# Cross-attention logits from a product of query and key weights kept in DRAM, in a one-core decoder kernel

**Trace summary.** One profiled execution on the slowest core, in us unless ns is written; L12 is line 12 of the kernel. 1 busy time (PEld: TensorE's weight loads), 2 busy tenths in 40 slices (PEclk: granted clock), 3 DMA queues, 4 the chain that ended last, 5 costly groups with the idle time before them and its releaser, 6 DMA issues. The chain is left out here.

```text
span 3844.0 us, 80864 instructions
## 1 busy us (share of the span) xinstructions
PE 3675.0 (96%) x32204; PEld 3370.0 (88%) x32204; DVE 3261.0 (85%) x5419; ACT 2933.0 (76%) x4723; POOL 976.1 (25%) x1100
## 2 busy tenths in 40 slices
PE   5779999999999999999999999999999999999977
PEld 4669999999989999899999999999999899999954
DVE  7778989889888989888898889898898889885447
ACT  4558888888888888888888878888888888786621
POOL 1222232223222222222222222322222222220000
PEclk7769999999999999999999999999999999999979
DMA  6568877878777787778777878778787777772000
GB/s 154 109 113 161 165 151 148 164 147 159 155 147 154 156 155 154 152 155 156 153 150 156 157 145 165 149 149 163 148 161 157 150 154 150 145 140 45 10 26 19
DMA packets 209190, 533.26 MB, mean 139 GB/s; under 512 B 25392, under 2 KB 62768, under 8 KB 208816
## 3 DMA queue, kind: packets, MB, share of 16 engines
q0 software_dynamic: 151776, 432.06, 62.5%
q1 hardware_dynamic: 57040, 96.04, 7.8%
HBM read 94.96 MB, written 1.05 MB: 25 GB/s over the span
## 5 line engine op out<-in xcount | busy, mean ns | idle before, releaser
L407 POOL DMA_DIRECT2D sums<-relu x1024 | 904.6, 941 | 2427.4 <-DVE relu L923 1755.9
L795 ACT ACTIVATE probT<-banks 128x512 f32<-128x512 f32 (+1 forms) x2048 | 937.9, 513 | 550.8 <-PE banks L448 547.3
L600 PE MATMUL banks<-ctxT,qk_sb 128*128 128x400 f32 (+1 forms) x6144 | 1250.6, 352 | 4.2 <-DVE nmA L1118 3.5
L600 PEld LDWEIGHTS banks<-ctxT,qk_sb 128*128 128x128 f32 x6144 | 1091.1, 189 | 7.5 <-DVE nmA L1118 4.7
L448 PE MATMUL banks<-ident,prob 128*128 128x128 f32 (+1 forms) x6848 | 944.1, 276 | 58.0 <-ACT sums L770 50.0
L918 DVE SCALAR_TENSOR_TENSOR sums<-relu,slope,sums 128x1601 f32<-128x1601 f32 x497 | 935.3, 1882 | 43.8 <-ACT relu L748 43.5
L448 PEld LDWEIGHTS banks<-ident,prob 128*128 128x128 f32 (+1 forms) x6848 | 784.4, 142 | 194.0 <-issue 87.4
L784 ACT ACTIVATE prob<-prob,nm 128x1601 f32<-128x1601 f32 x512 | 838.6, 1638 | 88.2 <-DVE nm L1118 82.6
L1118 DVE CUSTOM_DVE_ANT_0 prob<-banks,sums 128x1200 f32<-128x1200 f32 x512 | 719.2, 1405 | 197.6 <-PE banks L600 108.8
L748 ACT ACTIVATE relu<-dist,neg_knot 128x1601 f32<-128x1601 f32 x512 | 838.0, 1637 | 31.3 <-DVE sums L918 20.8
L635 PE MATMUL banks<-probT,value 128*64 128x128 f32 (+1 forms) x13312 | 784.1, 275 | 24.2 <-DVE xcur L1075 24.2
(11 more groups left out here) (150 smaller groups left out, 2177.8 us busy)
## 6 DMA issues: line engine op xcount, KB each, us to landing
sums<-relu POOLq DMA_DIRECT2D x512, 400.5 KB, 5.7
sums<-relu POOLq DMA_DIRECT2D x512, 400.0 KB, 4.2
dist<-in_fside SPq DMA_DIRECT2D x16, 1601.0 KB, 9.3
wpair<-in_wpair SPq DMA_DIRECT2D x128, 192.0 KB, 3.8
maskb<-in_mask SPq DMA_DIRECT2D x16, 800.5 KB, 7.4
ctxT_in<-in_ctxT SPq DMA_DIRECT2D x16, 800.5 KB, 6.0
wo<-in_wo SPq DMA_DIRECT2D x256, 32.0 KB, 3.2
sums<-maskb POOLq DMA_DIRECT2D x15, 400.5 KB, 4.6
```

The costliest lines, as they stand in the source:

```text
L407: nc.gpsimd.dma_start(sums[:, parity, BY_DMA, lo:hi], buf[:, lo:hi], accum_op=ALU.add).then_inc(added[i], 16)
L600: last = mat(psum[:, 3 * c + i, 0:z - a], qk_sb[:, parity, qp, k % 2, (k // 2) * P:(k // 2 + 1) * P].bitcast(F32R), ctxT[:, s % 2, cp, a:z ...
L795: last = fun(probT[0:m, (u - 1) % 2, ts[0]:ts[-1] + 1, :], psum[0:m, 4 + g % 2, 0:len(ts) * P].rearrange("p (t q) -> p t q", q=P), ACT.Copy)
```

**Starting point.**

| | before |
|---|---|
| median of three runs | 3847.93 us |
| profiled execution, its own time | 3845.82 us |
| its span | 3844.0 us |
| granted TensorE clock, mean | 0.971 |
| TensorE busy | 3675.0 us (96%) |
| VectorE busy | 3261.0 us (85%) |
| ScalarE busy | 2933.0 us (76%) |
| GpSimd busy | 976.1 us (25%) |
| DMA moved | 533.26 MB, mean 139 GB/s |

**Reference program.**

```python
def _attention(x, src, dist, bias, Wq, Wk, Wv, Wo, Wth, bth, Wto, bto):
    q = jnp.einsum('bfd,dnh->bfnh', x, Wq) * H ** (-0.5)
    k = jnp.einsum('btd,dnh->btnh', src, Wk)
    v = jnp.einsum('btd,dnh->btnh', src, Wv)
    hbias = jax.nn.relu(dist[..., None] @ Wth + bth)
    qs_bias = (hbias @ Wto + bto)[..., 0]
    logits = jnp.einsum('btnh,bfnh->bnft', k, q) + bias + qs_bias[:, None]
    w = jax.nn.softmax(logits, axis=-1)
    out = jnp.einsum('bnft,btnh->bfnh', w, v)
    return jnp.einsum('bfnh,nhd->bfd', out, Wo)
for i in range(4):
    x = x + _attention(_norm(x), ctx, fside, mask, Wq[i], Wk[i], Wv[i], Wo[i], ...)
    x = x + relu(_norm(x) @ Wf1[i] + bf1[i]) @ Wf2[i] + bf2[i]
```

**Modification.** For each of 32 pairs (4 layers x 8), the product of Wq and Wk is made once for each head (contraction over its 64 dimensions), two pairs in each of the 16 self-attention groups. The raw weights are loaded 256 KB at a time, the products go through PSUM banks 4 and 5, are scaled on ScalarE and stored to DRAM, and the load of a pair's weights takes them from there, with Wv as a transfer of its own. QK of a pair is then two products of 256 columns from the normed, transposed input; the Q product, its copy and q_sb are gone. In self-attention the four heads' twelve transposes fill banks 4, 5 and 6 with three copies of 512 columns, and stand ahead of the next group's scores.

```diff
-    if G < GROUPS - 1:
-        slots[0].append(("Q", G + 1))
...
-        q_sb = sb("q_sb", [P, 2, S])
+
+        product = sb("product", [P, 4, P])
...
+        products = nc.dram_tensor("products", (L * PAIRS, P, 2, P), F32).ap()
...
+        wqk = flatV[:, 2304:3328].rearrange("p (i r a c) -> p i r a c", i=2, r=2, a=2)
...
-                    sp.dma_start(wpair[:, p % 2], d["wpair"][weights_row(G + 2)]).then_inc(w_ld[p % 2], 16)
+                    sp.dma_start(wpair[:, p % 2, 0:2], products[weights_row(G + 2)]).then_inc(w_ld[p % 2], 16)
+                    sp.dma_start(wpair[:, p % 2, 2], d["wv"][weights_row(G + 2)]).then_inc(w_ld[p % 2], 16)
...
-            for b in range(1, B):
-                sp.wait_ge(sa_qkv, FT * b)
-                sp.dma_start(sa_xT, d["xT"][b]).then_inc(xT_ld, 16)
+            def store_products(i):
+                sp.wait_ge(product_copied, i + 1)
+                sp.dma_start(products[2 * i:2 * i + 2].rearrange("r p a c -> p r a c"),
+                             product[:].rearrange("p (r a) c -> p r a c", r=2)).then_inc(product_st, 16)
+
+            for i in range(CHUNKS):
+                if i % SG == 0 and i // SG < B - 1:
+                    sp.wait_ge(sa_qkv, FT * (i // SG + 1))
+                    sp.dma_start(sa_xT, d["xT"][i // SG + 1]).then_inc(xT_ld, 16)
+                if i >= 2:
+                    sp.wait_ge(multiplied, i - 1)
+                sp.dma_start(wqk[:, i % 2], d["wqk"][2 * i:2 * i + 2].rearrange("r p a c -> p r a c")).then_inc(wqk_ld[i % 2], 16)
+                if i >= 1:
+                    store_products(i - 1)
+                if i == 2:
+                    sp.wait_ge(product_st, 16)
+                    for p in range(2):
+                        sp.dma_start(wpair[:, p, 0:2], products[p]).then_inc(w_ld[p], 16)
+            store_products(CHUNKS - 1)
+            sp.wait_ge(product_st, 16 * CHUNKS)
...
-            def sa_outputs(b, g):
+            def sa_turn_group(b, g):
+
                 group = b * SG + g
                 for h in range(GH):
                     pe.wait_ge(sa_exp, GH * group + h + 1)
-                    if h >= 2:
-
-                        pe.wait_ge(sa_pTc, GH * group + h - 1)
                     for c in range(3):
-                        last = turn(psum[:, 4 + h % 2, c * P:(c + 1) * P], s_sa[:, g % 2, h, c * P:(c + 1) * P])
-                    last.then_inc(sa_pT, 1)
-                pe.wait_ge(sa_pTc, GH * group + GH)
+                        i = 3 * h + c
+                        last = turn(psum[:, 4 + i // 4, i % 4 * P:(i % 4 + 1) * P], s_sa[:, g % 2, h, c * P:(c + 1) * P])
+                        if i % 4 == 3:
+                            last.then_inc(sa_pT, 1)
+
+            def sa_outputs(b, g):
+                group = b * SG + g
+                pe.wait_ge(sa_pTc, 3 * (group + 1))
+                multiply_weights(group)
                 if g == 0:
...
+            def multiply_weights(i):
+
+                pe.wait_ge(wqk_ld[i % 2], 16 * (i // 2 + 1))
+                for r in range(2):
+                    for h in range(2):
+                        k = slice(h * HD, (h + 1) * HD)
+                        last = mat(psum[:, 4 + h, r * P:(r + 1) * P], wqk[k, i % 2, r, 0, :], wqk[k, i % 2, r, 1, :],
+                                   start=True, stop=True)
+                last.then_inc(multiplied, 1)
+
             def sa_batch(b, more):
 
                 for g in range(SG):
+                    if b + g > 0:
+                        pe.wait_ge(product_copied, b * SG + g)
+                    sa_turn_group(b, g)
...
-                elif name == "Q":
-                    weights_there(at)
-                    last = mat(ps[:, 0:S], wpair[:, at % 2, 0, :], xnT[:, 0], start=True, stop=True)
...
-                    pe.wait_ge(six_copied, SIX["Q", at] + 1)
-                    last = mat(ps, wpair[:, at % 2, 1, :], q_sb[:, :, :].rearrange("p h c -> p (h c)"),
-                               start=True, stop=True)
+                    weights_there(at)
+                    pe.wait_ge(six_copied, SIX["XN1", at // PAIRS] + 1)
+                    for h in range(2):
+                        last = mat(ps[:, h * S:(h + 1) * S], wpair[:, at % 2, h, :], xnT[:, 0], start=True, stop=True)
...
+                    flat_pT = pT_sa.rearrange("p a b -> p (a b)")
+                    for j in range(3):
+                        act.wait_ge(sa_pT, 3 * group + j + 1)
+                        fun(flat_pT[:, j * 4 * P:(j + 1) * 4 * P], psum[:, 4 + j, :], ACT.Copy).then_inc(sa_pTc, 1)
                     if g < SG - 1:
                         sa_exps(b, g + 1)
                     elif not more:
                         value_copy("V0", 0, 1)
                         value_copy("V1", 0, 2)
-                    for h in range(GH):
-                        act.wait_ge(sa_pT, GH * group + h + 1)
-                        fun(pT_sa[:, h, :], psum[:, 4 + h % 2, 0:3 * P], ACT.Copy).then_inc(sa_pTc, 1)
-
+
+                    act.wait_ge(multiplied, group + 1)
+                    if group > 0:
+                        act.wait_ge(product_st, 16 * group)
+                    fun(product[:].rearrange("p (r h) c -> p h r c", h=2),
+                        psum[:, 4:6, 0:2 * P].rearrange("p h (r c) -> p h r c", r=2), ACT.Copy, scale=-float(HD) ** -0.5
+                        ).then_inc(product_copied, 1)
...
-            def query_copy(G, bank=6):
-
-                act.wait_ge(six, SIX["Q", G] + 1)
-                for h in range(2):
-                    k = slice(h * HD, (h + 1) * HD)
-                    last = fun(q_sb[k, h, :], psum[k, bank, 0:S], ACT.Copy, scale=-float(HD) ** -0.5)
-                last.then_inc(six_copied, 1)
...
-                    if k == 0 and G < GROUPS - 1:
-                        query_copy(G + 1)
...
-    wpair = np.concatenate([by_pair(Wq), turned(Wk), by_pair(Wv)], axis=3)
+    wqk = np.stack([turned(Wq), turned(Wk)], axis=3)
```

More of the change, by code:

```diff
@@ L79 @@
 DRAIN6 = [("PVb", GROUPS - 1), ("O", GROUPS - 1)] + [(name, STEPS - 1) for name in ("XN2", "H0", "H1", "Y")]
-ALL6 = [("XN1", 0), ("Q", 0)] + [t for G in range(GROUPS) for slot in bank6_slots(G) for t in slot] + DRAIN6
+ALL6 = [("XN1", 0)] + [t for G in range(GROUPS) for slot in bank6_slots(G) for t in slot] + DRAIN6
 ALL7 = [("V0", 0), ("V1", 0), ("QK", 0)] + [t for G in range(GROUPS) for slot in bank7_slots(G) for t in slot]
@@ L89 @@
 CHAINED_FIRST = HID
+CHUNKS = B * SG
+assert 2 * CHUNKS == L * PAIRS
 LINE_PAIR = 3
@@ L180, in build @@
         added = sems("added0", "added1")
+        (multiplied, product_copied, product_st) = sems("multiplied", "product_copied", "product_st")
+        wqk_ld = sems("wqk_ld0", "wqk_ld1")
         (six, six_copied, seven, seven_copied) = sems("six", "six_copied", "seven", "seven_copied")
@@ L305, in _ @@
             for p in range(2):
-                sp.dma_start(wpair[:, p], d["wpair"][p]).then_inc(w_ld[p], 16)
+                sp.dma_start(wpair[:, p, 2], d["wv"][p]).then_inc(w_ld[p], 16)
                 load_wo(p, p)
@@ L382, in _ @@
             for ld in w_ld:
-                sp.wait_ge(ld, 16 * GROUPS // 2)
+                sp.wait_ge(ld, 32 * GROUPS // 2)
             for ld in wo_ld:
@@ L518, in sa_batch @@
                     sa_head_scores(b + 1, 0)
-                else:
-                    bank6(("Q", 0), 3)
                 pe.wait_ge(sa_on, (b + 1) * SG)
@@ L534, in weights_there @@
             def weights_there(G):
-                pe.wait_ge(w_ld[G % 2], 16 * (G // 2 + 1))
+                pe.wait_ge(w_ld[G % 2], 32 * (G // 2 + 1))
             def bank6(task, bank=6):
@@ L661, in pair @@
                         pe.wait_ge(turn_copied, 1)
+                        pe.wait_ge(product_copied, CHUNKS)
                         last_value(p).then_inc(turned, 1)
@@ L857, in _ @@
                 sa_batch(b, b < B - 1)
-            query_copy(0, 3)
             every_pair(pair)
@@ L939, in split_low @@
                 v.tensor_tensor(low.bitcast(F32R), ctxT_in[:], high, ALU.subtract).then_inc(ctxT_split, 1)
-            v.memset(q_sb[:], 0.0)
             def coefficients():
@@ L1184, in pair @@
                     for task in tasks6:
-                        if task[0] not in FIRST and task[0] != "Q":
+                        if task[0] not in FIRST:
                             copy6(task)
@@ L1315 @@
         "wqkvT": f("L0_attn_Wqkv").T, "woT": f("L0_attn_Wo").T,
-        "wpair": wpair.reshape(L * PAIRS, P, 3, P), "wo": Wo.reshape(L * PAIRS, P, D),
+        "wqk": wqk.reshape(L * PAIRS, P, 2, P), "wv": by_pair(Wv).reshape(L * PAIRS, P, P), "wo": Wo.reshape(L * PAIRS, P, D),
         "wth": f("L0_xattn_Wth").reshape(L, HID)[steps].reshape(1, -1),
```

**Forecast.** The prediction took TensorE to bound the kernel from about 285 to 3640 us. It summed 3848 - 56 (main part) - 6 (self-attention) = 3786 us, range 3764 to 3812.

**Outcome.** The edit saved 1.7% of the run time.

The kernel after takes 3780.56 us (median of 4 runs, 3774.22 to 3782.43) against 3846.72 us before (4 runs, 3845.24 to 3848.05): ratio 0.9825, 95% interval 0.9808 to 0.9842, so 66 us less. It lies in the forecast range, 5 us under the forecast 3786 us, but the two terms of the sum were both far off, by 22 and 24 us in opposite directions, and cancelled.

What follows compares the result with a forecast made beforehand.

Steps and rivals of the forecast that it cites:

- the two terms of the sum: Main part likeliest about 56 us shorter (43 to 76); self-attention 6 us sooner (20 sooner to 15 later).
- TensorE bounds the main part, so what it no longer does comes off nearly one for one: Main part: TensorE busy 1978 of 2000 us, so 127 pairs save 43 to 76 us, likeliest about 56.
- VectorE, whose slack the forecast looked at: Main part: VectorE, 11% idle, can follow a pair shortened by 2%.
- The price of the Q product, 0.51 us: Main part, each head pair: the lost Q product saves 0.51 us net, by the rate of the QK product.
- QK in four instructions gives back up to 0.17 us a pair: Main part: four QK instructions of 256 columns need twice the weight loads, 1.19 against 1.02 us a pair.
- ScalarE loses 0.76 us a pair, and QK no longer waits: Main part: ScalarE has 0.76 us less work a pair, and QK no longer waits for its copy.
- waits of 38 us against 24 us of new work: Self-attention: about 38 us of waits over the stage against 24 us of weight products and a longer chain; 6 us sooner.
- The wait that was counted for the transposes: Self-attention: three-bank transposes remove the wait of the third and fourth heads, 30 us in 200.
- The new place ahead of the scores, which the forecast held to be a cost for VectorE: Self-attention: transposes now precede the next group's scores, which delays VectorE; no separate size given.
- The 128 instructions, forecast at 187 ns each: Self-attention: 16 weight products of eight instructions, 133 ns in the main part, estimated 187 ns at clock 0.71, 24 us.
- The busy time of 78.6 us in 100: Self-attention: TensorE has only 78.6 us busy in 100, at a granted clock of 0.71.
- The rival, that VectorE's chain sets the pair and products stretch self-attention, to 3858 us: Main part only 10 us shorter, self-attention 20 us longer from waiting transfers; chance of slower by over 0.2%: 0.03.

**Why the prediction was right in its total and wrong in its parts.**

The forecast was 3786 us, made of 56 us less in the main part and 6 us less in self-attention. The kernel after takes 3780.6 us against 3846.7, with 34 us from the main part and 30 us from self-attention. One term was 22 us too large and the other 24 us too small, so that the total is right to 5 us is luck.

**The main cause, in two halves.** Self-attention ends sooner since its transposes stand ahead of the next group's scores and have a third bank: with that alone put into the kernel before it ends 40.1 us sooner (239.7 against 279.8 us) and the kernel takes 3805.4 us. Making the weight products there gives 6 to 10 us back. The main part is shorter since each pair lost the Q product on TensorE and its two copies on ScalarE. With the product alone put back on TensorE into the kernel after, the time rose to 3797.7 us: 17 us are the product's. The main part is then still 16 us shorter than before (3382.2 against 3398.3), while the two copies are gone from ScalarE and QK no longer follows them; which of these two it is was not tried.

**"TensorE bounds the main part, so what it no longer does comes off nearly one for one": this step failed.** It rested on TensorE being busy 1978 of 2000 us. That is a mean over all units, and in six pairs of eight one unit was within 0.08 us of another limit: there TensorE comes to banks 4 and 5 just as ScalarE, 0.60 us of a value copy and 1.64 us of a bias term later, has copied them. 55 us were taken off TensorE (127 times 0.434 us), and putting them back cost 17. When the value copy on ScalarE was shortened from 0.60 to 0.28 us, with TensorE's work untouched, 26 us went. ScalarE, busy 82% of the time before, was the limit in the one slot that mattered, and not VectorE, whose slack the forecast looked at. Under "Identifying the Most-Contended Engine" in its Perfetto Trace Analysis, the Trainium skill says that TensorE's busy share is not a good measure of how close a kernel is to its roofline, because its instructions are pipelined. In this case too the share was no measure of what was left: it stayed at 99% of the main part while a wait of 0.35 us moved into six pairs of eight.

**The price of the Q product, 0.51 us: it was 0.434 us** from start to start. The forecast's rate of 2 ns a column came from busy times, which still held the tail of the modelled ends.

**"QK in four instructions gives back up to 0.17 us a pair": nothing.** From start to start it takes 0.866 us against 0.861. A weight load is recorded with 190 ns and the products of 256 columns start 217 ns apart, so the doubled loads found room.

**"ScalarE loses 0.76 us a pair, and QK no longer waits": both came about, but the sum had no term for them.** They are what is left to explain the 16 us that the main part stays shorter with the Q product back on TensorE. In the traces, 5.5 of these lie in the second unit of the seventh pair of a step, where VectorE had waited 0.54 us for a bias term of ScalarE that now starts 0.9 us sooner; 9 lie in the last unit of the second pair, where TensorE had waited for VectorE's residual sums.

**Self-attention, "waits of 38 us against 24 us of new work", 6 us: mis-sized on both sides.** The wait that was counted for the transposes was right in kind. But before the transposes alone it was 50.0 us over the stage, with 20.1 in the first group alone, outside the stretch from 60 us on that the forecast read:

```profile
PE banks L448 <- ACT sums L770: 50.0, 13, 20.1
```

A third bank alone gained 12 us, and there TensorE's wait mostly moved to the output products. The new place ahead of the scores, which the forecast held to be a cost for VectorE, gained 28 more: ScalarE's wait for the score minima, 45.6 us from 60 to 245 us before, is 19.8 us with the transposes changed alone. Of the 40 us together, TensorE's idle time accounts for 19 (84 to 65 us over the stage); its busy time for the same 911 instructions fell by 21 (196 to 175 us), which the forecast had no term for. And the new work cost not 24 us but 6 to 10, nearly all of it one wait: the first raw weights were asked for at 39.6 us and came at 48.1, and the first output products start 10 us later. The 128 instructions, forecast at 187 ns each, keep TensorE busy for 12.0 us in all, and mostly found room in waits. The busy time of 78.6 us in 100 that the forecast took for self-attention came from 200 to 300 us, a stretch that ran 20 us into the main part; from 200 to 250 us it was 36.4 us in 50. Under "Optimizing Tensor Performance", "Matmuls", in Perfetto Trace Analysis, the Trainium skill wants independent groups of matmuls to rotate through PSUM banks so that the copies of one overlap the matmuls of the next. The runs agree, but the overlap came only with the order of the copies: 12 us for the bank, 28 for the order.

**The rival, that VectorE's chain sets the pair and products stretch self-attention, to 3858 us:** it did not come about. A chain did give back 37 of the 55 us that TensorE lost in the main part (putting them back cost 18 there), but it ran through ScalarE's copies. And self-attention ended sooner, not 20 us later.

**What to carry to other kernels.**

A busy share of 99% says that an engine is the limit on average. Before counting work taken off it at full price, look at the very slot where it goes: if the next instruction reuses a buffer that another engine frees, the gain there is only the distance to that release, here 0.08 of 0.43 us. Measure from start to start, for the modelled ends hid 0.16 us of the wait here. And when a wait is to be taken away, a further buffer can leave most of it in place until the copies that free it are also issued earlier: here idle time fell by 2 us with the bank alone and by 19 with both.

**What the runs showed of the hardware that was not expected.**

In self-attention TensorE's granted clock, a mean between its levels of 1.2 and 2.4 GHz, was 0.70 to 0.72 of full from 50 to 250 us before, with 36.4 to 41.8 us busy in each 50. With the transposes changed alone it was 0.76 to 0.80 from 50 to 200 us, and with the weight products as well 0.73 to 0.80 from 50 to 250 us, with 40.5 to 42.7 us busy (the last 50 us end in the main part's first products). A score product of 256 columns took 562 ns in the mean before, 482 with the transposes alone and 463 after (40 to 245 us). So part of the gain of closing waits came through the clock. An estimate from the whole stage: TensorE's 196 us at 0.71 would be 181 us at the 0.77 of the transposes alone, so some 15 of the 40 us, if all of its busy time goes with the clock.

A weight product over 64 rows of the array is recorded with 272 ns at best, about as long as one over 128 rows (275 ns in the mean). But two of them that use the two halves of the rows start 7 ns apart: the eight of a group start within 0.44 us, where eight over 128 rows need 0.78.
